# Multi-head attention with the row maximum inside the contraction, a key table with zero halves, a lookup table by DMA, and four order tables

### What does this kernel compute?

```python
def _L1_xattn_ref(q, k, v):
    qh = q.reshape(B, S, KV, G, D).transpose(0, 2, 3, 1, 4)
    kh = k.reshape(B, S, KV, D).transpose(0, 2, 1, 3)
    vh = v.reshape(B, S, KV, D).transpose(0, 2, 1, 3)
    scores = jnp.einsum('bkgsd,bktd->bkgst', qh, kh) / scale
    weights = jax.nn.softmax(scores, axis=-1)
    out = jnp.einsum('bkgst,bktd->bkgsd', weights, vh)
    return out.transpose(0, 3, 1, 2, 4).reshape(B, S, E)

x = _layernorm(x + _L0_attn_ref(x, ...))     # linear attention
x = _layernorm(x + _L0_xattn_ref(x, ctx, ...))
x = _layernorm(x + _L0_ffn_ref(x, ...))      # experts as low-rank terms
x = _layernorm(x + _L1_attn_ref(x, ...))     # selective scan
x = _layernorm(x + _L1_xattn_ref(x, ctx, ctx))
x = _layernorm(x + _L1_ffn_ref(x, ...))      # 16 experts and a shared one
```

### What was edited?

- Minus the maximum is no longer added by separate products. Row 48 of each 64-row half of the query operand `q_t` receives it, and the key operand `k_t` holds ones in that row. The maxima are transposed, copied to SBUF and written into `q_t` by two small DMAs from ACT's queue, in two parts (phases `bn0`, `bn1`) of 16 heads each. The `bm` phases now go group by group instead of token tile by token tile.
- The keys are laid down twice side by side in a buffer of their own, `k_tok`. Sixteen transposes instead of 32 turn them, and the copies to `k_t` take only the half of the rows that belongs to each version; the other half of `k_t` is zeroed once. Before, GpSimd zeroed the whole of `big` in each round.
- The table `expand` comes by DMA and isn't built by GpSimd.
- `x5t` and `hid1` get a buffer of their own, and several small tensors move into `arena`.
- Each of PE, DVE and GpSimd has an order table of its own, and ACT and SyncE share the fourth. All tables have new numbers.

```diff
+HW = 48
...
-BACK = ["bq1", "bq2", "bq3"] + BMAX + BG + ["ba1", "ba2", "br1", "br2", "br3"] + BE + ["bout"]
-AFTER = {"load": 2, "qkv": 1, "at0": 1, "at1": 1, "at2": 2, "at3": 2, "at5": 3, "at6": 2, "at7": 3, "oa": 2, "ob":
...
-AFTER_PE = {"load": 2, "qkv": 1, "at0": 1, "at1": 2, "at2": 2, "at3": 1, "at5": 3, "at6": 2, "at7": 3, "oa": 2,
...
-AFTER_DVE = {"load": 2, "qkv": 1, "at0": 1, "at1": 1, "at2": 2, "at3": 2, "at5": 3, "at6": 2, "at7": 3, "oa": 2,
...
+BACK = ["bq1", "bq2", "bq3"] + BMAX[:9] + ["bn0"] + BMAX[9:] + BG[:1] + ["bn1"] + BG[1:] + ["ba1", "ba2", "br1", "br2", "br3"] + BE + ["bout"]
+AFTER = {"load": 2, "qkv": 1, "at0": 2, "at1": 3, "at2": 1, "at3": 1, "at5": 3, "at6": 3, "oa": 1, "ob": 7, "xa": 1,
+         "xb": 2, "xc": 3, "xd": 4, "fa1": 1, "fa2": 1, "fa3": 2, "fg2": 2, "fg3": 1, "fg5": 1, "fd1": 1, "fd2": 2,
+         "fd3": 1, "m1": 4, "m4": 2, "d1": 1, "d2": 2, "d3": 3, "d4": 1, "s0": 1, "s1": 1, "s2": 1, "s5": 1, "s6": 1,
+         "s7": 2, "s9": 2, "s11": 1, "s12": 1, "u2": 1}
+AFTER_POOL = {"load": 3, "at2": 5, "at3": 4, "at7": 18, "oa": 8, "xd": 1, "fg5": 3, "fd2": 3, "m1": 3, "m4": 2, "m5":
+              6, "d3": 1, "d4": 1, "s0": 1, "s2": 1, "s3": 1, "s4": 1, "s6": 1, "s7": 1, "s8": 2, "s10": 2, "s12": 2,
+              "u1": 1}
+AFTER_PE = {"load": 2, "qkv": 3, "at1": 1, "at2": 1, "at3": 2, "at5": 2, "at6": 2, "at7": 5, "oa": 2, "ob": 4, "xa":
+            1, "xb": 1, "xc": 3, "xd": 5, "fa1": 1, "fa2": 1, "fa3": 1, "fg0": 1, "fg1": 1, "fg2": 2, "fg5": 2, "fd1":
+            1, "fd2": 1, "fd3": 3, "m1": 2, "m5": 2, "d1": 1, "d2": 2, "d3": 2, "d4": 1, "s0": 2, "s1": 1, "s2": 1,
+            "s3": 1, "s5": 1, "s6": 1, "s7": 1, "s9": 2, "s10": 1, "s11": 1, "s13": 1}
+AFTER_DVE = {"load": 3, "at0": 1, "at1": 1, "at2": 2, "at3": 2, "at5": 2, "at6": 2, "at7": 5, "oa": 2, "ob": 1, "xa":
+             5, "xc": 4, "xd": 3, "fa1": 1, "fa3": 1, "fg0": 3, "fg1": 1, "fg2": 1, "fg3": 1, "fg5": 2, "fd1": 1,
+             "fd2": 1, "fd3": 1, "m3": 4, "m5": 3, "d2": 2, "d3": 1, "d4": 2, "s0": 1, "s1": 2, "s2": 1, "s5": 1,
+             "s6": 1, "s7": 1, "s8": 1, "s10": 2, "s11": 1, "s12": 1, "s15": 1}
...
-        k_sl = big[:, :].rearrange("p (n v w) -> p n v w", v=2, w=P)
-        k_tr = big[:, :].rearrange("p (t n w) -> p t n w", t=TT, w=P)
+
+        k_tok = sb("k_tok", [P, TT, HKV, P], BF16)
+        k_sl = k_tok[:, :, :, :].rearrange("p t g (v w) -> p (t g) v w", v=2)
         probs = big[:, :].bitcast(F32).rearrange("p (r n) -> p r n", r=4)
         q_t = sb("q_t", [P, HQ // 2, S], BF16)
         k_t = sb("k_t", [P, HKV, 2, S], BF16)
...
-        nmx = sb("nmx", [P, TT, HQ])
-        nmb = sb("nmb", [P, TT, HQ], BF16)
-        nm_t = sb("nm_t", [P, S], BF16)
+        nmx = sb("nmx", [P, TT, 2, 2, HQ // 4])
+        nmb = sb("nmb", [P, TT, 2, HQ // 2], BF16)
+        nm_t = sb("nm_t", [HQ // 2, 2, S], BF16)
...
         thg, hraw = ao[:, 4:6, :], ao[:, 6:8, :]
-        spare = k_t[:, :, :, :].rearrange("p g v t -> p (g v t)").bitcast(F32)
...
+
+        ORDER, ORDER_POOL = merged(AFTER), merged(AFTER_POOL)
+        ORDER_PE, ORDER_DVE = merged(AFTER_PE), merged(AFTER_DVE)
...
             sp.dma_start(wr1[:, :, :], ins["wr1"]).then_inc(weights_in, 16)
...
             g.memset(v32[:, :, :, :], 0.0).then_inc(init, 1)
-            pool.wait_ge(init, 10)
+            g.memset(k_tok[:, :, :, :], 1.0).then_inc(init, 1)
+            g.memset(k_t[:, :, :, :], 0.0).then_inc(init, 1)
+            pool.wait_ge(init, 12)
             g.memset(v32[:, :, :, HD1:HD1 + 1], 1.0).then_inc(init, 1)
-            for t in (bcp, nm_t, c_t):
+            for t in (bcp, c_t):
                 g.memset(t[:, :], 0.0).then_inc(init, 1)
...
                 g.memset(x4[:, 0, i:i + 1], 0.0).then_inc(s_.sem, s_.total)
-
-            def fill_expand():
-                g.memset(expand[:, :], 0.5).then_inc(expand_filled, 1)
-                for k in range(3):
-
-                    r = slice(32 * k, 32 * k + 32)
-                    n = E1 * IE
-                    pool.wait_ge(expand_filled, 1 + 3 * k)
-                    g.affine_select(out=expand[r, 0:n], in_=expand[r, 0:n], compare_op=ALU.is_ge, fill=0.0, base=0,
-                                    pattern=[[1, n]], channel_multiplier=-IE).then_inc(expand_filled, 1)
-                    pool.wait_ge(expand_filled, 2 + 3 * k)
-                    g.affine_select(out=expand[r, 0:n], in_=expand[r, 0:n], compare_op=ALU.is_ge, fill=0.0,
-                                    base=IE - 1, pattern=[[-1, n]], channel_multiplier=IE).then_inc(expand_filled, 1)
-                    g.affine_select(out=expand[r, n:], in_=expand[r, n:], compare_op=ALU.is_equal, fill=0.0,
-                                    base=-E1, pattern=[[0, MT1 * P - n]], channel_multiplier=1)\
-                        .then_inc(expand_filled, 1)
-                pool.wait_ge(expand_filled, 10)
...
 
+                    pool.wait_ge(c_in, b * 16 + 16)
+                    pool.wait_ge(*pb.at("kt1", b - 1))
                     pool.wait_ge(*pb.at("av7", b - 1))
-                    pool.wait_ge(c_in, b * 16 + 16)
                     settle()
-                    g.memset(big[:, :], 0.0).then_inc(gf.step("zero_k"), 1)
+                    g.memset(q_sl[:, :, HW:], 0.0).then_inc(gf.step("zero_q"), 1)
                     g.tensor_copy(v32[:, :, :, 0:HD1], c_tok[:, :, :].rearrange("p t (g d) -> p t g d", d=HD1))\
                         .then_inc(gf.step("v32"), 1)
                     flat = c_tok[:, :, :].rearrange("p t c -> p (t c)")
@@ -515,22 +500,20 @@
                     kr3 = kr[:, :, :].rearrange("p t (g d) -> p (t g) d", d=HD1)
                     g.tensor_scalar(krf, flat, float(HD1) ** -0.5, None, ALU.mult).then_inc(gf.step(), 1)
 
-                    def slot(v, j):
-                        return k_sl[:, :, v, v * 64 + 8 * j:v * 64 + 8 * j + 8]
+                    def slot(j):
+                        return k_sl[:, :, :, 8 * j:8 * j + 8]
 
 
                     for part, slots in enumerate(((0, 2, 5), (1, 3), (4,))):
                         pool.wait_ge(*gf.last(b))
                         settle()
-                        g.tensor_copy(slot(0, slots[0]), kr3).then_inc(gf.step(), 1)
-                        pool.wait_ge(*gf.last(b))
-                        settle()
-                        for v in range(2):
-                            for j in slots[1 - v:]:
-                                ins_ = g.tensor_copy(slot(v, j), slot(0, slots[0]))
-                                ins_.then_inc(gf.step("k_split" if part == 2 else None), 1)
+                        for j in slots:
+                            ins_ = g.tensor_copy(slot(j), kr3.unsqueeze(2).to_broadcast([P, TT * HKV, 2, HD1]))
+                            ins_.then_inc(gf.step("k_split" if part == 2 else None), 1)
                         if part < 2:
-                            g.tensor_tensor(kr3, kr3, slot(0, slots[0]), ALU.subtract).then_inc(gf.step(), 1)
+                            pool.wait_ge(*gf.last(b))
+                            settle()
+                            g.tensor_tensor(kr3, kr3, slot(slots[0])[:, :, 0, :], ALU.subtract).then_inc(gf.step(), 1)
                 if ph == "d4":
                     scan_input(b, 0)
                     scan_input(b, 1)
@@ -560,7 +543,7 @@
                 if ph == "bout":
                     rsqrt(rsb, veb, db.at("ve_ln6", b), gb, "rs_ln6")
 
-            run(pool, front, back, [gf], [gb], ORDER)
+            run(pool, front, back, [gf], [gb], ORDER_POOL)
 
 
         @block.scalar
...
@@ -710,13 +693,13 @@
 
             def back(b, ph):
                 if ph == "bq1":
-                    for i in (0, 2):
-                        act.wait_ge(*pb.at(f"kt{i}", b))
-                        copy(k_t[:, 2 * i:2 * i + 2, :, :].rearrange("p g v t -> p (g v t)"), halfword(K[i]), ab,
-                             f"kt{i}")
+                    act.wait_ge(*pb.at("kt0", b))
+                    for v in range(2):
+                        r = slice(64 * v, 64 * v + 64)
+                        copy(k_t[r, 0:4, v, :], halfword(K[0])[r, :].rearrange("p (g t) -> p g t", g=4), ab, "kt0")
                 if ph == "bq2":
 
-                    act.wait_ge(*pb.at("kt3", b))
+                    act.wait_ge(*gf.at("zero_q", b))
                     act.wait_ge(*df.at("x4", b))
                     xf = x4[:, :, :].rearrange("p t (h d) -> p (t h) d", d=HD1)
                     qf = xq[:, :, :].rearrange("p t (h d) -> p (t h) d", d=HD1)
@@ -729,11 +712,16 @@
                     for i in (0, 2):
                         act.wait_ge(*pb.at(f"qt{i}", b))
                         copy(q_t[:, 4 * i:4 * i + 4, :].rearrange("p h t -> p (h t)"), halfword(K[i]), ab, f"qt{i}")
+                if ph in ("bn0", "bn1"):
+                    i = ("bn0", "bn1").index(ph)
+                    act.wait_ge(*pb.at(f"nm{i}", b))
+                    copy(nm_t[:, i, :], halfword(K[2])[0:HQ // 2, 0:S], ab, f"nm{i}")
```

(128 more changed lines are left out.)

### What did one profiled run look like?

One profiled execution on the slowest core, in us unless ns is written; L12 is line 12 of the kernel. 1 busy time (PEld: TensorE's weight loads), 2 busy tenths in 40 slices (PEclk: granted clock), 3 DMA queues, 4 the chain that ended last, 5 costly groups with the idle time before them and its releaser, 6 DMA issues.

```text
span 1109.9 us, 16110 instructions
## 1 busy us (share of the span) xinstructions
PE 922.7 (83%) x4963; PEld 686.5 (62%) x4992; DVE 711.1 (64%) x1452; ACT 410.8 (37%) x902; POOL 396.7 (36%) x436
## 2 busy tenths in 40 slices
PE   5638445798999998699999998799989997685997
PEld 4426323574678786574678786664778785333886
DVE  4272569886446699695446799694456899743333
ACT  4101264333423754135323755126224753243221
POOL 2270348421015487130015587030024785000222
PEclk9868768799999999899999998899999998878999
DMA  5200300002003421202014330202012320200342
GB/s 192 102 1 0 140 0 0 1 2 102 2 16 106 162 82 34 83 2 102 1 31 144 109 93 22 84 1 102 1 58 82 103 87 0 82 1 1 105 151 81
DMA packets 21392, 68.46 MB, mean 62 GB/s; under 512 B 2668, under 2 KB 4460, under 8 KB 20148
## 3 DMA queue, kind: packets, MB, share of 16 engines
q1 hardware_dynamic: 21300, 67.32, 18.6%
HBM read 66.27 MB, written 1.05 MB: 61 GB/s over the span
## 4 chain that ended last, share of the span: by engine, by line
issue 33%; PE 31%; DVE 21%; POOL 7%; ACT 6%; DVEq 0%; POOLq 0%; DMA 0%; ACTq 0%; SPq 0%
PE B L781 19%; PE F L781 10%; DVE arena L1423 9%; POOL arena L489 2%; DVE nmx L1487 2%; POOL rs L457 2%; DVE q_t L1554 1%; ACT q_t L765 1%; ACT F L704 1%; POOL arena L478 1%; ACT arena L577 1%; POOL arena L490 1%; POOL arena L468 1%; PE B L1055 1%; ACT decay L573 1%
## 5 line engine op out<-in xcount | busy, mean ns | idle before, releaser
L781 PE MATMUL B<-k_t,mw 128*128 128x256 f32 x896 | 219.1, 389 | 0.0
L781 PEld LDWEIGHTS B<-k_t,mw 128*128 128x128 f32 x896 | 173.2, 196 | 26.0 <-issue 1.7
L558 POOL TENSOR_TENSOR k_t<-q_t 128x256 f32<-128x256 f32 x112 | 84.0, 751 | 240.7 <-DVE q_t L1559 232.4
L468 POOL TENSOR_TENSOR arena<-du,arena 128x1024 f32<-128x1024 f32 x64 | 150.3, 2357 | 32.3 <-ACT F L688 25.8
L704 ACT ACTIVATE F<-delta,a_neg 128x255 f32<-128x255 f32 x256 | 111.3, 467 | 125.1 <-DVE arena L1423 125.1
L1423 DVE TENSOR_TENSOR_SCAN arena<-F,arena 128x512 f32<-128x512 f32 x128 | 149.2, 1207 | 2.6 <-POOL arena L468 2.6
L781 PE MATMUL F<-arena,ident 128*128 128x256 f32 x384 | 112.6, 437 | 11.6 <-POOL arena L478 10.4
L781 PE MATMUL B<-mw,k_t 128*128 128x256 f32 x448 | 115.4, 382 | 0.6 <-POOL k_t L558 0.6
L1554 DVE SCALAR_TENSOR_TENSOR q_t<-q_t,B 128x256 f32<-128x256 f32 x112 | 47.1, 421 | 105.2 <-ACT q_t L765 104.4
L781 PEld LDWEIGHTS F<-arena,ident 128*128 128x128 f32 x384 | 79.3, 221 | 29.9 <-POOL arena L478 18.3
L781 PEld LDWEIGHTS B<-mw,k_t 128*128 128x128 f32 x448 | 81.9, 192 | 10.8 <-POOL k_t L558 1.0
(11 more groups left out here) (243 smaller groups left out, 1524.6 us busy)
## 6 DMA issues: line engine op xcount, KB each, us to landing
mw<-in_w_moe SPq DMA_DIRECT2D x112, 384.0 KB, 3.1
room<-in_w_f SPq DMA_DIRECT2D x4, 2672.0 KB, 9.6
room<-in_w_l SPq DMA_DIRECT2D x4, 1280.0 KB, 5.9
w_m<-in_w_m SPq DMA_DIRECT2D x1, 2112.0 KB
x_tok<-in_x_tok SPq DMA_DIRECT2D x4, 256.0 KB, 6.0
x_t<-in_x_t SPq DMA_DIRECT2D x4, 256.0 KB, 6.2
y<-x SPq DMA_DIRECT2D x4, 256.0 KB, 3.1
w_lb<-in_w_lb SPq DMA_DIRECT2D x1, 504.0 KB
```

The source lines that it names most:

```text
L468: g.tensor_tensor(state(n).rearrange("p d (s t) -> p d s t", s=2), du[:, 2 * dp:2 * dp + 2, :].unsqueeze(2).to_broadcast([P, 2, 2, S]), b_ ...
L558: g.tensor_tensor(hid1[:, m % 3, :], hraw[:, m % 2, :], crs[:, (m // 2) % 2, m % 2, :], ALU.mult)\
L781: return t_.matmul(dst, lhsT, rhs, start=start, stop=stop, skip_group_check=True)
```

### How long did it take before?

| | |
|---|---|
| time, median of 3 | 1110.81 us (1109.4 to 1116.21) |
| profiled execution, its own time | 1111.63 us |
| its span | 1109.9 us |
| mean granted TensorE clock | 0.918 |
| busy PE / DVE | 922.7 us (83%) / 711.1 us (64%) |
| busy ACT / POOL | 410.8 us (37%) / 396.7 us (36%) |

### What was predicted before the run?

PE was taken as the loop's bound, with DVE taking over near the scan. Loop 22 us, lone back 7 and idle time 9 were summed to 38 us less, giving 1073 us, range 1050 to 1095.

### Faster or slower?

Change in run time: -3.0%.

The changed kernel takes 1083.82 us in the median of six runs (1071.44 to 1090.2), the kernel before 1111.53 us (1109.4 to 1116.21). The ratio is 0.9701, with a 95% interval of 0.9665 to 0.9737. That is 33 us less by the ratio (0.0299 of 1111.53). The ratios in this document leave out runs more than 1.5% above the fastest of their kernel, here the one of 1090.2 us. The quotient of the two medians is 0.9751, or 28 us less, so the gain is known to about 5 us only: 28 to 33 us.

What follows compares the result with a forecast made beforehand.

Steps and rivals of the forecast that it cites:

- The expand table was built off the path: Lone front: GpSimd's build of the expand table was taken to delay nothing, so its removal was priced at nothing.
- In the loop I count 90% of 24: Three loop rounds: PE loses 24 us of work; 90% counted, as DVE is the bound in part: 22 us.
- 3 us a round from PE's idle time: Loop rounds: four order tables and shorter work on the keys may take away idle time of PE, 9 us in all.
- The lone back, 7.5 us from the products and keys: Lone back: PE loses 7.5 us; nearly all of the 0.44 us saved per phase is on the path, 7 us counted.
- The 64 transposes of keys fewer, 3.5 us: PE's attention work: 64 key transposes go, at an estimated 0.055 us each, 3.5 us of PE time.
- The DMAs of the maxima at no price: Attention: the DMA for the maxima has other score work before its first reader, so it costs nothing.
- The strongest way to the other side: Every round: finer tables, different on each engine, make engines wait for another's phase; 13 us a round, time 1112 us.

### Why was the prediction right as a sum and wrong in its parts?

The forecast was 1073 us, in a range of 1050 to 1095; the measured 1083.82 us lies in it. It had priced 38 us, and 28 to 33 were measured. But the 38 us were priced for PE's lost work and the order tables, which gave about 17, and the other 16 came from a part priced at nothing. That the sum came near was luck.

The main cause of the gain is in two halves. About 16 us are the lookup table of the experts, which GpSimd no longer builds during the lone front: with that alone the kernel took 0.9855 of the time before. The other 17 are the removal of the products that added minus the maximum together with the new order tables, and need both: with these two and the table by DMA, and the keys and maxima as before, the kernel took 0.9701 of the time, the ratio of the whole change (by medians 0.9673 and 0.9751). How far they need each other, with the table by DMA throughout: with the old order tables all of the attention's changes (products, keys, maxima) gave 0.9855 to 0.9815, 4 us; with the new ones the products alone gave 0.9888 to 0.9701, 21 us. The difference between the two is about 16 us, uncertain by some 12 as I estimate from the four intervals. The products away with the table by DMA and the old order tables were not run, and which of the four order tables does it was not tried.

- **"The expand table was built off the path" failed.** GpSimd's build had no reader for more than a hundred microseconds, which is all that was looked at. But it ran from 64 to 85 us beside DVE's router operations, and several of those did not finish before the GpSimd instruction that they met: a copy of 4 elements a row took 2.11 us and 0.17 without the build. PE waited for them. These operations took 13.2 us longer in all, and the scan's first product came 11.8 us later than without the build. The Trainium skill, in "SBUF — State Buffer", section "Who interferes with whom", says that one port pair is shared by the two engines, that DVE's copies and tensor_scalar operations can take it in their 2-port modes, and that the one that comes second then "fully blocks". The trace agrees: a scalar operation on 2 elements a row ended at 81.68 us, the GpSimd instruction at 81.65.
- **"In the loop I count 90% of 24" failed.** PE was 44 to 47 of 50 us busy, and I took that as its being the bound for whatever it loses. With the products alone taken away the kernel ran at 0.9919, 9 us less and not 28. In the stretch from a round's first to its last exponential PE was 95% busy; the 64 products that went had cost it 7 us there by their spacing, and the stretch became 2.7 us shorter in two rounds and 1.1 in the one where the granted clock fell for a while. PE's idle time in it grew from 1.8 to 4.6 us, with waits for ACT and for the layer norms of the next front. The busy share told that PE was first in line, not how close behind the second stood.
- **The order tables were priced as a term of their own, 3 us a round from PE's idle time.** They have no price of their own. With products, keys and maxima as before they gave nothing that shows (0.9888 against 0.9855 without them, with intervals that overlap); with these changed they gave 12 us (0.9815 to 0.9701). In the second and third round 6.4 of the 10.3 us that they saved in the traces were PE's busy time for the same products, at a granted clock of 0.99 and not 0.96 to 0.97, and 3.9 were its idle time. The sum had a term for the products and one for the tables, and none for what they are worth to each other or for the clock.
- **The lone back, 7.5 us from the products and keys, was right in kind and too large.** A steady phase went from 1.54 to 1.23 us and not to 1.10, as ACT's exponentials (2.24 us for four) became the bound, and the first phases wait for the second part of the maxima. All 16 phases together went from 24.4 to 22.2 us. The whole stretch from the last scan's first product to the end gave 4 us in the traces.
- **The 64 transposes of keys fewer, 3.5 us, do not show.** A kernel with all the keys and maxima as before, but without the products and with the new tables, has the same ratio as the whole change, 0.9701; the intervals are half a per cent to either side, so some 5 us either way stay open.
- **The DMAs of the maxima at no price were not tested alone.** The whole shows no price within the same half per cent. But the stretch of the exponentials takes 29.8 us a round in the changed kernel and 28.2 in the kernel that leaves minus the maximum out, and PE waits 1.1 us in it for the copy of the maxima that goes ahead of the DMAs.
- **The strongest way to the other side, tables that make engines wait, hardly shows.** With the new tables on otherwise old code (but the table by DMA) the second round took 248.5 us against 243.4 with the old ones, and the third 243.8 against 243.0, in one trace each. The second round of the kernel before took 246.0 in its own trace, so 2.6 us of such a difference are spread.

### What carries over to other kernels?

Where two streams are merged by a fixed table, price a cut of work and the table together: the cut opens idle time that only a new order can use, and the new order has nothing to use without the cut; here the cut alone gave 9 us, the order alone nothing that shows, and both together about 17. Before counting a removed piece in full, look at how near the next bound is, not at the busy share of the first. And check what a helper engine runs beside, not only who reads its result: a long GpSimd instruction without a reader can hold small DVE operations that everything waits for, and a move in time alone can give back half: the same build at the very start of the kernel cost 8 us and not 16.

### What did the runs show that I had not expected?

- DVE and GpSimd hold each other for whole instructions, and either can lose. With the table's build moved to the start of the kernel a DVE scalar operation on 16 elements a row took 2.50 us beside one of GpSimd's selects (the instructions that fill the table), and 0.17 without; and a select that takes 0.82 us alone took 5.10 beside a DVE tensor product of 4.41 us, which has two inputs in SBUF.
- Not all DVE operations wait. Just ahead of the copy that was held for 2.11 us, with GpSimd in the same select, two MAX8 on 8 elements took 0.15 and 0.17 us, with the build and without it.
- A kernel without 64 products a round can have a slower PE for a while: in one of three rounds the mean granted clock in the stretch of the exponentials was 0.95 without the products under the old tables, and it was 1.00 in the two others, in all three with the products, and in all three without them under the new tables. Why that round differs is open.
- The changed kernel's runs spread over 19 us (1071.44 to 1090.2), those of before over 7. The fastest had a mean clock of 0.935, the slowest 0.919. The profiled run was the fastest: its lone front reached the scan 4.9 us before that of the kernel with nothing but the table by DMA. What sets the clock's course from run to run wasn't tried.
